# One pipeline of attention over two blocks, with other lags, another order of groups on each engine, and the heads' outputs in the values' PSUM bank

## What was changed

Both blocks run as one pipeline on every engine, from step -1 of block 0 to step 37 of block 1, without a new start between them. `image(b, n, known, lag)` says which image of which block a group with this lag works on. The groups have new lags and a new order. The heads' outputs (`av`) go to `ps_v`, where they went to `ps_q`; the gate's logits and ranks go to `ps_o`, where they went to `ps_a`.

| engine | before, one step n | after, one step n |
|---|---|---|
| PE | aT(n), scores(n-1), oT(n-2), qk(n), proj(n-2), v(n), s(n), tT(n-3), heads(n-1) with mT(n) inside, logits(n-3), ranks(n-4) | scores(n-2), oT(n-3), qk(n), s(n-1), v(n-1), tT(n-4), mT(n-1), heads(n-2), aT(n+1), logits(n-4), ranks(n-5), proj(n-3) |
| DVE | aT(n), values(n-1), oT(n-2), routing(n-4, n-5), q/k parts(n), residual(n-2), maxima(n), qm(n), logits(n-3), o(n-1) | residual(n-4), logits(n-5), oT(n-3), routing(n-5, n-6), k_low, maxima(n-1), values(n-1), qm(n-1), q/k parts(n), o(n-2), aT(n+1) |
| ACT | aT(n), p_hi(n-1), oT(n-2), probs(n-1), hi(n), xn(n+1), tT, rows, xh | p_hi(n-2), oT(n-3), probs(n-2), xn(n+1), xh, hi(n), tT, rows, aT(n+1) |
| POOL | p_lo(n-1), then norm(n+1) or root(n-2) | norm(n+1) or root(n-4), then p_lo(n-2) |

Here aT, oT, tT and mT are transposes, s the first scores for the row maxima, scores the final ones, and proj the projection behind the heads. The core of the diff (the groups of ACT, whose bodies stay as they were, and the bodies of moved products are left out):

```diff
-LAG = 3
+FRONT = 6
+TAIL = 6
...
+        def pipeline(eng, step, turn, split=None):
+            for n in range(-1, FRONT):
+                step(0, n, n % 2, n)
+            begin = FRONT // 2
             if split:
                 with eng.Fori(begin, begin + EXPERTS) as pair:
+                    step(0, pair * 2, 0, None)
                     split(pair - begin)
+                    step(0, pair * 2 + 1, 1, None)
                 begin += EXPERTS
+            with eng.Fori(begin, IMAGES // 2 - 1) as pair:
+                step(0, pair * 2, 0, None)
+                step(0, pair * 2 + 1, 1, None)
+            step(0, IMAGES - 2, 0, IMAGES - 2)
+            turn()
+            step(0, IMAGES - 1, 1, IMAGES - 1)
+            for n in range(TAIL + 2):
+                step(1, n, n % 2, n)
+            with eng.Fori(TAIL // 2 + 1, IMAGES // 2 - 1) as pair:
+                step(1, pair * 2, 0, None)
+                step(1, pair * 2 + 1, 1, None)
+            for n in range(IMAGES - 2, IMAGES + TAIL):
+                step(1, n, n % 2, n)
...
+        def image(b, n, known, lag):
+
+            if known is None:
+                return b, n - lag
+            at = b * IMAGES + known - lag
+            return divmod(at, IMAGES) if 0 <= at < BLOCKS * IMAGES else None
...
+            def step(b, n, p, known):
+                count = lambda lag: b * IMAGES + n - lag + 1
+                i = of_block(b, n, known, -1, 0)
+                if i is not None:
+                    norm(i, 1 - p)
+                i = of_block(b, n, known, 4, 1)
+                if i is not None:
+                    root(i, p)
+                if image(b, n, known, 2):
+                    pool.wait_ge(p_ready, count(2))
+                    for r in range(ROWS):
+                        last = tt(p_lo[:, p, r], probs[:, r], p_hi[:, p, r], ALU.subtract)
+                    last.then_inc(p_lo_ready, 1)
...
+                found = image(b, n, known, 4)
+                if found:
+                    block, i = found
+                    dve.wait_ge(pr_ps, count(4))
+                    to = (stream, inner)[block][:, i, :]
+                    stt(out=to, in0=ps_o[0:SEQ, 0:DIM], scalar=1 / A_SCALE, in1=to,
+                        op0=ALU.mult, op1=ALU.add).then_inc(att_done, 1)
+                    dve.wait_ge(att_done, count(4))
...
+                if j is not None:
+                    dve.wait_ge(logit_read, j + 1)
+                if k is not None:
+
+                    nc.vector.tensor_tensor(seen[:, q], seen[:, p], hits[:, p], ALU.add).then_inc(seen_ready, 1)
+                if j is not None:
+                    experts(j, q)
+                if k is not None:
+                    place_rows(k, p)
+                if image(b, n, known, 1):
+                    dve.wait_ge(parts_ready, count(1))
+                    nc.vector.tensor_scalar(k_low[:, q], k_low[:, q], slot_rows[:, 1:2], slot_rows[:, 2:3],
+                                            ALU.mult, ALU.add)
+                    nc.vector.tensor_scalar(q_high[:, q], hi[:, q, 0], slot_rows[:, 1:2], None, ALU.mult)\
+                        .then_inc(operands, 1)
+                    dve.wait_ge(s_ps, count(1))
+                    nc.vector.tensor_reduce(mpad[:, q, :, :, HEAD].rearrange("q g r -> q r g"),
+                                            ps_s[0:SEQ, :, 0:GROUPS * SEQ].rearrange("q r (g k) -> q r g k", g=GROUPS),
+                                            AX.X, ALU.max, negate=True).then_inc(max_ready, 1)
...
+                if image(b, n, known, 2):
+                    dve.wait_ge(av_ps, count(2))
+                    av = ps_v[0:SEQ, 0:HEADS * AV].rearrange("s (h d) -> s h d", h=HEADS)
+                    nc.vector.reciprocal(rec[:, p], av[:, :, HEAD:HEAD + 1]).then_inc(rec_done, 1)
...
+            def step(b, n, p, known):
                 q = 1 - p
+                count = lambda lag: b * IMAGES + n - lag + 1
+                if image(b, n, known, 2):
+                    pe.wait_ge(qm_ready, count(2))
...
                     last.then_inc(st_ps, 1)
+                if image(b, n, known, 3):
+                    pe.wait_ge(o_ready, count(3))
+                    if image(b, n, known, 4):
+                        pe.wait_ge(att_done, count(4))
+                    j, k = of_block(b, n, known, 5, 1), of_block(b, n, known, 6, 1)
+                    if j is not None:
+                        pe.wait_ge(logit_read, j + 1)
+                    if k is not None:
+                        pe.wait_ge(rank_read, k + 1)
...
                     last.then_inc(oT_ps, 1)
+                found = image(b, n, known, 0)
+                if found:
+                    pe.wait_ge(aT_ready, count(0))
+                    if image(b, n, known, 1):
+                        pe.wait_ge(parts_ready, count(1))
...
                     last.then_inc(qk_ps, 1)
+                found = image(b, n, known, 1)
+                if found:
+                    pe.wait_ge(qk_ready, count(1))
+                    if image(b, n, known, 2):
+                        pe.wait_ge(p_ready, count(2))
...
+                    last.then_inc(s_ps, 1)
...
+                    last.then_inc(v_ps, 1)
+                late = of_block(b, n, known, 4, 1)
+                if late is not None:
+                    pe.wait_ge(xh_ready, late + 1)
+                    if image(b, n, known, 3):
+                        pe.wait_ge(oT_ready, count(3))
+                    else:
+                        pe.wait_ge(att_done, count(4))
+                        if late >= 1:
+                            pe.wait_ge(logit_read, late)
+                        if late >= 2:
+                            pe.wait_ge(rank_read, late - 1)
...
+                    last.then_inc(tT_ps, 1)
+                if found:
+                    pe.wait_ge(max_ready, count(1))
...
+                    last.then_inc(mT_ps, 1)
+                if image(b, n, known, 2):
+                    pe.wait_ge(p_lo_ready, count(2))
+                    pe.wait_ge(v_ready, count(1) if found else count(2))
...
+                        pe.matmul(ps_v[0:SEQ, h * AV:(h + 1) * AV], p_hi[:, p, r, g, :], values[:, p, h, :],
...
+                        last = pe.matmul(ps_v[0:SEQ, h * AV:h * AV + HEAD + 1], p_lo[:, p, r, g, :],
...
+                    last.then_inc(av_ps, 1)
+                if image(b, n, known, -1):
+                    pe.wait_ge(xn_ready, count(-1))
+                    if found:
+                        pe.wait_ge(qm_ready, count(1))
...
+                    last.then_inc(aT_ps, 1)
+                if late is not None:
+                    pe.wait_ge(tT_ready, late + 1)
...
+                    last.then_inc(logit_ps, 1)
+                j = of_block(b, n, known, 5, 1)
+                if j is not None:
+                    pe.wait_ge(hits_ready, j + 1)
+                    if not isinstance(j, int) or j >= 1:
+                        pe.wait_ge(seen_ready, j)
...
+                found = image(b, n, known, 3)
+                if found:
+                    pe.wait_ge(oT_ready, count(3))
...
                     last.then_inc(pr_ps, 1)
             pe.wait_ge(consts, CONSTS)
+            pe.wait_ge(w_lo_ready, 3)
+            def turn():
+                pe.wait_ge(route_in, 16 * ROUTE_LOADS)
+                pe.wait_ge(w_lo_ready, 3 * BLOCKS)
+            pipeline(pe, step, turn)
```

More of the change, by code:

```diff
@@ L404, in tiles, with of_block @@
             body(TILES // SLOTS - 1, TILES // SLOTS - 1)
[L406 to L419, removed]
+        def image(b, n, known, lag):
[3 more added lines that the diff above has]
+            return divmod(at, IMAGES) if 0 <= at < BLOCKS * IMAGES else None
+        def of_block(b, n, known, lag, wanted):
+            found = image(b, n, known, lag)
+            return found[1] if found and found[0] == wanted else None
         def hidden_bank(u, third):
@@ L622, in root @@
                 pool.wait_ge(root_t, 4 * i + 3)
-            def keep(i, p):
+                tt(nmr_s[:, p], mr_s[:, p], minus_one[0:SEQ, :], ALU.mult).then_inc(root_t, 1)
                 tt(nmr_t[:, i], mr_s[:, p], minus_one[0:SEQ, :], ALU.mult)
                 tt(rstd_t[:, i], rstd_s[:, p], ones[0:SEQ, 0:1], ALU.mult).then_inc(kept, 1)
[L628 to L635, removed]
-                    batch_norms(EARLY, IMAGES)
[L637 to L645, removed]
+            def step(b, n, p, known):
[11 more added lines that the diff above has]
+                    last.then_inc(p_lo_ready, 1)
+                ready = of_block(b, n, known, 6, 1)
+                if ready is not None:
+                    pool.wait_ge(slots_ready, ready + 1)
+                    pool.wait_ge(rows_filled, ready + 1)
+                if i is not None:
+                    tt(stream[:, i, :], stream[:, i, :], inner[:, i, :], ALU.add).then_inc(res_done, 1)
+                if b == 0 and known is not None and 1 <= known <= 3:
+                    weight_low(1, known - 1)
```

(185 more changed lines are left out.)

291 lines of the change are left out of this document (104 added, 187 removed).

## What the kernel has to compute

```python
h = tokens(x) @ W                          # 32 images of 49 patches, layer norm folded in
h = concatenate([h, txt], axis=1)          # 81 rows of 192 for each image
h = h + attn(_layernorm(h))                # block 0: 12 heads of 16
x = _layernorm(h)                          # block 1 works on the normalised stream
a = attn(layernorm(x) * ln1_g + ln1_b)     # 12 heads of 16, softmax over 81 rows
x = x + a
t = layernorm(x) * ln2_g + ln2_b
top_val, top_idx = top_k(t @ gate_w.T + gate_b, 2)     # two of eight experts for each row
out = sum over the two experts of softmax(top_val) * (gelu(t @ w1[e].T + b1[e]) @ w2[e].T + b2[e])
h = h + x + out

# attn, for one image
q, k, v = x @ w_qkv.T
a = softmax(q @ k.T * scale) @ v
a = a @ w_proj.T + b_proj
```

## Baseline

| what | value |
|---|---|
| median of 3 runs | 1053.76 us (1051.0 to 1054.77) |
| profiled execution, its own time / its span | 1057.49 us / 1055.7 us |
| busy over the span | PE 869.3 us (82%), DVE 707.1 us (67%), ACT 467.5 us (44%), POOL 454.8 us (43%) |
| 105 to 790 us (the two blocks of attention) | PE busy 582.9 us of 685 us |
| 300 to 440 us (block 0) | PE busy 125.03 us of 140 us, granted clock 0.54 |
| 600 to 760 us (block 1) | PE busy 142.88 us of 160 us, DVE busy 130.02 us, granted clock 0.53 |
| 840 to 1056 us (experts) | PE busy 197.49 us of 216 us, granted clock 0.97 |
| short PE groups of one image in block 1 | transposes of `mpad` 0.67 us and of `xn` 0.49 us, logits 0.68 us, ranks 0.42 us twice |

### Its profile

How to read it: one execution, slowest core, us unless ns; L and a number is a source line. 1 busy time by engine, 2 the same in 40 slices (tenths; PEclk the granted TensorE clock), 3 DMA queues, 4 the chain that set the end, 5 groups by cost and what they waited for, 6 DMA issues and landing times.

```text
span 1055.7 us, 28770 instructions
## 1 busy us (share of the span) xinstructions
PE 869.3 (82%) x10148; PEld 780.6 (74%) x10149; DVE 707.1 (67%) x2286; ACT 467.5 (44%) x918; POOL 454.8 (43%) x801
## 2 busy tenths in 40 slices
PE   7872887687889997988888889889861899999993
PEld 7772776677778886777777778778751699999993
DVE  6485667766766664668888878878875465656561
ACT  1141344434443333355555555555542355555552
POOL 1021533433433346255556456456463044444343
PEclk9985555555555555555555555555555699999997
DMA  8881021121100000000000000001005033333332
GB/s 269 241 193 35 21 81 45 51 84 45 52 0 0 0 1 1 2 2 11 10 28 14 10 28 14 10 11 31 10 15 153 15 52 57 51 54 49 55 51 26
DMA packets 30154, 49.61 MB, mean 47 GB/s; under 512 B 5585, under 2 KB 22548, under 8 KB 30076
## 3 DMA queue, kind: packets, MB, share of 16 engines
q1 hardware_dynamic: 17431, 37.83, 12.8%
q0 software_dynamic: 11136, 9.55, 6.5%
q10 hardware_dynamic: 1541, 1.62, 0.5%
HBM read 34.26 MB, written 13.50 MB: 45 GB/s over the span
## 4 chain that ended last, share of the span: by engine, by line
PE 37%; issue 23%; POOL 21%; DVE 9%; DMA 5%; ACT 2%; SPq 1%; POOLq 1%; DVEq 0%; ACTq 0%
PE ps_s L1432 10%; POOL p_lo L582 10%; PE ps_q L1311 6%; PE ps_q L1447 4%; PE ps_o L1447 3%; POOL routed L648 3%; DVE mpad L1063 2%; PE ps_o L1320 2%; PE ps_v L1327 2%; POOL rstd_s L619 1%; PE ps_a L1356 1%; PE ps_v L1227 1%; POOL stream L628 1%; DMA pixT<-in_pixT 1%; POOL rstd L574 1%
## 5 line engine op out<-in xcount | busy, mean ns | idle before, releaser
L582 POOL TENSOR_TENSOR p_lo<-probs,p_hi 81x243 f16<-81x243 f32 x256 | 164.7, 674 | 178.2 <-ACT probs L752 177.2
L1311 PE MATMUL ps_q<-aT,w_qk 96*128 96x81 f16 x2304 | 169.5, 271 | 40.4 <-DVE aT L1006 26.4
L1311 PEld LDWEIGHTS ps_q<-aT,w_qk 96*128 96x128 f16 x2304 | 158.3, 145 | 52.8 <-DVE aT L1006 29.8
L1432 PE MATMUL ps_s<-xs,w 97*128 97x256 f16 (+1 forms) x1008 | 121.4, 281 | 6.8 <-DVE xs L1184 4.8
L1371 PE MATMUL ps_q<-values,p_hi 81*81 81x33 f16 x768 | 110.4, 224 | 12.7 <-POOL p_lo L582 8.6
L1371 PEld LDWEIGHTS ps_q<-values,p_hi 81*81 81x81 f16 x768 | 106.0, 173 | 16.9 <-POOL p_lo L582 9.2
L1432 PEld LDWEIGHTS ps_s<-xs,w 97*128 (+1 forms) x1008 | 99.9, 100 | 24.0 <-issue 9.0
L1373 PE MATMUL ps_q<-values,p_lo 81*81 81x17 f16 x768 | 108.2, 211 | 0.0
L1373 PEld LDWEIGHTS ps_q<-values,p_lo 81*81 81x81 f16 x768 | 103.3, 175 | 0.0
L1188 DVE TENSOR_TENSOR hs<-h,hs 128x512 f16<-128x512 f32 x84 | 55.4, 685 | 64.5 <-ACT hs L814 64.5
L663 POOL DMA_INDIRECT out<-ys,picked x56 | 87.0, 1553 | 17.8 <-issue 17.7
(11 more groups left out here) (220 smaller groups left out, 1925.6 us busy)
## 6 DMA issues: line engine op xcount, KB each, us to landing
w_whole<-in_e SPq DMA_DIRECT2D x16, 576.0 KB
pixT<-in_pixT SPq DMA_DIRECT2D x16, 392.0 KB, 9.1
pix<-in_pix SPq DMA_DIRECT2D x16, 360.0 KB
picked<-routed SPq DMA_DIRECT2D x28, 194.0 KB, 2.4
w_center<-in_w_center SPq DMA_DIRECT2D x5, 576.0 KB, 6.5
out<-stream SPq DMA_DIRECT2D x4, 486.0 KB
routed<-padding SPq DMA_DIRECT2D x9, 194.0 KB, 5.2
w_qk<-in_qk SPq DMA_DIRECT2D x2, 576.0 KB
```

Source lines behind the costliest of these rows:

```text
L582: last = tt(p_lo[:, p, r], probs[:, r], p_hi[:, p, r], ALU.subtract)
L1311: last = pe.matmul(ps_q[:, (a * GROUPS + g) * SEQ:(a * GROUPS + g + 1) * SEQ], w_qk16[:, block, w, c, a, g, :], aT[:, p, x, c, :], start=( ...
L1432: last = pe.matmul(bank[:, m * WIDE:(m + 1) * WIDE], w1[0:k, bass.ds(first + at, 128)], xs[0:k, p, x, c, :], start=(i == 0), stop=(i == le ...
```

## Timing with the edit

Slower: a run takes 5.0% more time than it did.

The changed kernel takes 1106.38 us (median of 4 runs, 1103.76 to 1108.64) against 1054.26 us before: a ratio of 1.0496 with a 95% interval of 1.0459 to 1.0533. The profiled execution took 1108.64 us with a span of 1106.8 us. TensorE is busy 884.8 us, VectorE 714.9 us, ScalarE 466.4 us and GpSimd 446.1 us, each within 2% of before: hardly any work was added, the engines wait more.

The account below looks back on a forecast made before the run. The prediction took a tighter loop of waits between engines in each block to bound the kernel: 1053.76 + 38 (block 1) + 29 (block 0) - 8 (new start), about 1113 us. It forecast 1112 us, range 1030 to 1155 us.

Parts of the forecast that it names:

- Block 1, the main cause: In block 1, the loop from projection through residual, routing and maxima takes 12.6 us a step against 11.4 us: +38 us.
- The new start between the blocks: Between block 0 and block 1, taking away the new start saves perhaps 8 us.
- Block 0: the step that failed: In block 0, `p_lo` behind GpSimd's norm makes a step about 10.6 us, +0.9 us over 32 images: +29 us.
- The other side: In attention, TensorE holds the full clock, both loops fit below the old steps, near 985 us; faster had chance 0.19.

## Looking back

### Why the prediction came out right, and the step of it that failed

The forecast was 1112 us, from 1030 to 1155 us, slower; 1106.38 us was measured.

**Block 1, the main cause: held.** A step's time here is the distance between the starts of two images' row maxima. The prediction said that the projection, now last on TensorE, with the residual first on VectorE behind it and the routing ahead of the row maxima, closes a loop of 7.3 + 5.6 = 12.9 us, in practice 12.6 us a step, against 11.4 us before. The profile shows 7.6 + 4.9 = 12.5 us, and +30.1 us over 27 steps where +38 us over 32 were forecast; VectorE's side was a little longer than forecast, TensorE's tail 0.7 us shorter because its short groups overlap. This loop is the main cause of the loss. With the placing of the rows alone moved behind the maxima the kernel took 1060.25 us, 46 us less, at 10.8 us a step; with the projection alone moved ahead of the maxima, no work taken away, 1078.61 us at 11.6 us a step.

**The new start between the blocks: too large.** Forecast were 8 us saved by running both blocks as one pipeline. From the row maxima of the last image of block 0 to those of image 4 of block 1 the kernel takes 9.4 us less, but most of that is one long step that changed sides: at the end of block 0 GpSimd works out the norms for block 1 and TensorE waits behind them, in a step of 15.6 us before and 14.3 us after, which now lies ahead of that stretch. With this step counted in the stretch both times, 3.6 us were saved.

**Block 0: the step that failed.** The prediction put block 0's loss on the low half of the probabilities (`p_lo`), which stands behind the norm on GpSimd, at 10.6 us a step, and priced it +29 us. That loop did not set the step: outside the weight split a step takes 9.4 us against 9.1 us, TensorE waits for `p_lo` only 2.7 us in all from 320 to 410 us, and it is busy 51.6 of the 55 us from 345 to 400 us, as it was in the kernel before. The prediction's 9.8 us for a step before was too long as well, since its stretch, 300 to 440 us, holds the step of 15.6 us at the blocks' border; and 10.6 - 9.8 = 0.8 us a step would have made 26 us, not 29.

From the first image to that border block 0 still lost 15.0 us, from something that the prediction did not name. ScalarE's part of the weight split, in an idle gap before, followed the copy of `aT` at the end of ScalarE's step; VectorE waited 1.87 us for it in each of eight pairs of steps (15.0 us in all) and then ran its own 3.0 us ahead of the residual. With ScalarE's part alone moved ahead of that copy the kernel took 1090.25 us, a pair 21.4 us as before the change, and block 0 up to the border 299.2 us, where the kernel before took 299.8 us. Moving VectorE's part alone, later in its step, brought 4 us only (1102.02 us): the same 3 us then held up the row maxima and GpSimd. That block 0 lost time as forecast was luck: 29 us were forecast from one cause, and 15.0 us came from another.

About 9.6 us more (4.4 us ahead of the first maxima and 5.2 us behind the last) were not forecast and no run isolated them. A part is scatter: in the five runs that only moved work the first maxima came at 101.8 to 103.6 us, against 104.9 us, with the same code ahead of them, and the two that moved the weight split alone took 282.9 and 283.2 us behind the last maxima, against 286.4 us. The total came within 6 us since errors cancel: block 0 and block 1 were priced 14 and 8 us too high, and the saving, 4 us too large, and the two ends that were left out took most of that back.

**The other side: did not come.** The prediction's way to a faster time was a TensorE that holds the full clock through much of attention. The granted clock was 0.50 in both blocks, where it had been 0.54 and 0.53. That loss is no main cause either: with the placing of the rows and ScalarE's part of the split moved at once the kernel took 1045.31 us, 0.8% under the kernel before (ratio 0.9917, 0.9895 to 0.994), and the clock in its steps of block 1 was still 0.50, as its windows show (window, length, busy times of TensorE, weight loads, VectorE, ScalarE and GpSimd, clock, DMA):

```profile
520.00:740.00 220.00, 205.17 (x2544) 184.88 (x2543) 166.53 (x739) 128.95 (x288) 134.07 (x265) 0.50 0.06 18
```

TensorE is busy 205.17 of 220 us there, against 208.72 of 260 us (520 to 780 us) in block 1 of the changed kernel. By these shares it works about 10.0 us in a step of 10.8 us and 10.1 us in a step of 12.5 us: the moves took waits away, not work. In the kernel before it was 227.10 of 260 us, 10.0 us in a step of 11.4 us. The lower clock may be what makes block 0's steps outside the split 9.4 us instead of 9.1 us; no run isolated that.

### What to carry to other kernels

A longer lag does not loosen a pipeline if two engines still hand each other the step's end: look for the group that is last on one engine and first awaited on the next, and add up what stands between it and the next mutual wait (here 7.6 + 4.9 us); a step cannot be shorter than that sum, whatever the engines' busy shares. Put nothing into that chain that no one in it waits for, such as the routing's placing, and when groups are reordered, check that work which hid in an idle gap (the weight split on ScalarE) still hides there. When two spans are cut into stretches, check that a step that comes once lies in the same stretch of both.

### What the runs showed of the hardware

VectorE and GpSimd hold each other up. Beside GpSimd's `p_lo` (four operations of 0.6 us), VectorE's short operations took 0.39 to 0.46 us longer each (`slot` 0.62 against 0.16 us, `dest` 0.57 against 0.17 us, `k_low` 0.74 against 0.35 us, `q_high` 0.68 against 0.28 us), while its maxima and values, which read PSUM, kept theirs (1.17 us beside `p_lo` and 1.16 us without it, 0.36 and 0.34 us). The other way, with VectorE's part of the weight split moved beside it, GpSimd's 81 x 1 addition took 3.39 us, against 0.26 us, beside that split's 3.01 us. The Trainium skill's page GPSIMD Engine Reference, section Key points, says that GpSimd "Shares its SBUF interfaces with VectorE", with contention where VectorE's instruction is in a 2-port performance mode or has two SBUF inputs. The trace agrees for the split, which has two SBUF inputs: in each of eight pairs of steps GpSimd's addition took 3.39 us and ended 0.1 us or less behind the split. In which mode the four short operations ran, no trace here shows. The kernel before had this too, on other operations of the routing (`hits` 0.56 us beside `p_lo`, 0.16 us without it in the changed kernel), so the change did not bring it in.

TensorE stayed at 1.2 GHz (0.50) in a stretch of block 1 where it was busy 205.17 of 220 us (520 to 740 us of the kernel with both moves); the experts' stretch of the kernel before, busy 197.49 of 216 us, had 0.97, close to 2.4 GHz.
